# A decoder block in FP32 on one core: which parts of WK, WQ and WV are rounded before the first attention scores, and the order of the loads

### What does this kernel compute?

```python
x = layernorm(x + linear_attention(x))     # elu(q)+1, elu(k)+1, kv summed over the rows, @ Wp + bp
q = fp8_round(x)   @ fp8_round(W_Q) + b_Q  # 16 heads of 64
k = fp8_round(ctx) @ fp8_round(W_K) + b_K
v = fp8_round(ctx) @ fp8_round(W_V) + b_V
pattern = softmax(where(causal, q @ k.T / 8, -1000))
x = layernorm(x + (pattern @ v) @ W_O + b_O)
x = layernorm(x + moe(x))                  # 8 experts, top 2, silu(g) * v
```

### What does the change do?

The weights are rounded in six parts of 128 x 1024 (each of WK, WQ and WV in the half for pairs 0 to 3 and the half for pairs 4 to 7), not in twelve pieces of 128 x 512. The first halves of WK and WQ are rounded in the prologue. The other four parts, the rest of WO and V of pair 0 go into the first 22 units of round 0, one operation at a time. K and Q of pair 1 come between the first scores, not in front of them. ScalarE's rounding of WO comes after the first exponentials. The loads are issued in the order of use, each group with a semaphore of its own, and the raw weight parts have buffers of their own, most of them tiles that are free at that time.

```diff
+TABLE_FIRST = [(7 if job == ("V", 1) else n, *job) for n, *job in TABLE_OWN for job in [tuple(job)]]
...
-        self.table = sorted(TABLE_OWN * own + TABLE_TAIL * tail + TABLE_NEXT * ahead)
+        first = own and not tail
+        self.table = sorted((TABLE_FIRST if first else TABLE_OWN) * own + TABLE_TAIL * tail + TABLE_NEXT * ahead)
...
+PROLOGUE = ([("kv", t) for t in range(TT)] + [("q", 0), ("q", 1), ("vTk", 0), ("vTkWp", 0), ("y", 0), ("y", 1),
+                                               ("K", 0), ("x1T", 0), ("x1T", 1), ("Q", 0)])
+V0_SLOT = 5
+WEIGHT_PARTS = (("K", 0), ("Q", 0), ("V", 0), ("K", 1), ("Q", 1), ("V", 1))
+ROUND_STEPS = {0: (2, 0), 1: (2, 1), 2: (2, 2), 3: (2, 3), 4: (3, 0), 6: (3, 1), 8: (3, 2), 10: (3, 3),
+               11: (4, 0), 13: (4, 1), 15: (4, 2), 16: (4, 3), 17: (4, 4), 18: (5, 0), 19: (5, 1), 20: (5, 2), 21: (5, 3)}
+WO_REST = {5: 0, 7: 1}
...
-        wO_raw = PT[0].rearrange("p a b -> p (a b)").rearrange("p (a b) -> p a b", b=DIM)
-        stage_w = [prob[:, n * BUFS // 2:(n + 1) * BUFS // 2].rearrange("p a b -> p (a b)") for n in range(2)]
+        wO_raw = PT[3].rearrange("p a b -> p (a b)").rearrange("p (a b) -> p a b", b=DIM)
+        magic_s = view(0, DC, SEQ)
+        kv_flat = kv_s.rearrange("p a b -> p (a b)").rearrange("p (a k b) -> p a k b", a=2, k=DC)
+        raw_w = [prob[:, 0:2], prob[:, 2:4], kv_flat[:, 0], kv_flat[:, 1],
+                 x1_s.rearrange("p a b -> p (a b)").rearrange("p (k b) -> p k b", k=DC), q_s]
+        magic_w = [prob[:, 4:6], prob[:, 6:8]] + [magic_s] * 4
...
+            def load_raw(j):
+                name, n = WEIGHT_PARTS[j]
+                sp.dma_start(raw_w[j], raw_of[name][:, n * SEQ:(n + 1) * SEQ].rearrange("(c p) n -> p c n", p=P)).then_inc(s_wraw[j], 16)
+
+            sp.dma_start(wk, Wk.rearrange("(c p) n -> p c n", p=P)).then_inc(s_wkv, 16)
+            sp.dma_start(wv, Wv.rearrange("(c p) n -> p c n", p=P)).then_inc(s_wkv, 16)
+            sp.dma_start(xT_s, xT[:, 0:SEQ].rearrange("(c p) t -> p c t", p=P)).then_inc(s_xT, 16)
+            sp.dma_start(bkv_b[:, 0:DIM], bk.partition_broadcast(P)).then_inc(s_bkv, 16)
+            sp.dma_start(bkv_b[:, DIM:2 * DIM], bv.partition_broadcast(P)).then_inc(s_bkv, 16)
             sp.dma_start(wq, Wq.rearrange("(c p) n -> p c n", p=P)).then_inc(s_wq, 16)
             sp.dma_start(bq_c, bq.rearrange("(c p) -> p c", p=P), allow_slow_non_contiguous=True).then_inc(s_wq, 16)
-            load_transposed(0)
-            for w, dst in ((Wk, wk), (Wv, wv), (Wp, wp)):
-                sp.dma_start(dst, w.rearrange("(c p) n -> p c n", p=P)).then_inc(s_wlin, 16)
-            sp.dma_start(bkv_b[:, 0:DIM], bk.partition_broadcast(P)).then_inc(s_wlin, 16)
-            sp.dma_start(bkv_b[:, DIM:2 * DIM], bv.partition_broadcast(P)).then_inc(s_wlin, 16)
-            sp.dma_start(bp_b, bp.partition_broadcast(P)).then_inc(s_wlin, 16)
+            load_raw(0)
+            sp.dma_start(cst[:, :], consts).then_inc(s_const, 16)
+            sp.dma_start(cT_s, cT[:, 0:SEQ].rearrange("(c p) t -> p c t", p=P)).then_inc(s_cT, 16)
+            sp.dma_start(wp, Wp.rearrange("(c p) n -> p c n", p=P)).then_inc(s_wp, 16)
+            sp.dma_start(bp_b, bp.partition_broadcast(P)).then_inc(s_wp, 16)
             load_rows(0)
-            for n, (w, _, k, c) in enumerate(raw_w):
-                if n >= 4:
-
-                    sp.wait_ge(s_wcvt, n - 3)
-                sp.dma_start(stage_w[0][:, (n % 4) * 512:(n % 4) * 512 + 512],
-                             w[k * P:(k + 1) * P, c * 512:(c + 1) * 512]).then_inc(s_wraw[n % 4], 16)
+            load_raw(1)
+            sp.dma_start(bQ_c, bQ.rearrange("(c p) -> p c", p=P), allow_slow_non_contiguous=True).then_inc(s_bias, 16)
+            sp.dma_start(bK_c, bK.rearrange("(c p) -> p c", p=P), allow_slow_non_contiguous=True).then_inc(s_bias, 16)
+            sp.dma_start(bV_b, bV.partition_broadcast(P)).then_inc(s_bias, 16)
             sp.dma_start(wO_raw, WO.rearrange("(c p) n -> p c n", p=P)).then_inc(s_wo, 16)
             sp.dma_start(wg, WgT.rearrange("(c p) n -> p c n", p=P)).then_inc(s_wo, 16)
-            sp.dma_start(bQ_c, bQ.rearrange("(c p) -> p c", p=P), allow_slow_non_contiguous=True).then_inc(s_wo, 16)
-            sp.dma_start(bK_c, bK.rearrange("(c p) -> p c", p=P), allow_slow_non_contiguous=True).then_inc(s_wo, 16)
-            sp.dma_start(bV_b, bV.partition_broadcast(P)).then_inc(s_wo, 16)
             sp.dma_start(bO_b, bO.partition_broadcast(P)).then_inc(s_wo, 16)
+            load_raw(4)
+            wait_read(sp, prologue().number("vTk"))
+            load_raw(2)
+            load_raw(3)
+            wait_read(sp, prologue().number("y", 1))
+            load_raw(5)
             sp.wait_ge(s_const, 16)
...
+                if r.i == 0 and p == PAIRS // 2:
+                    pe.wait_ge(s_wcvt, 4)
...
+                    if r.i == 0 and u + 1 == V0_SLOT:
+                        product(prologue(), "V", 0)
...
-            pe.wait_ge(s_wq, 16 * 2)
-            for _, job, k in prologue().table:
+            for job, k in PROLOGUE:
                 if (job, k) == ("kv", 0):
-                    pe.wait_ge(s_wlin, 16 * 6)
+                    pe.wait_ge(s_wkv, 16 * 2)
+                elif (job, k) == ("q", 0):
+                    pe.wait_ge(s_wq, 16 * 2)
+                elif job == "vTkWp":
+                    pe.wait_ge(s_wp, 16 * 2)
+                elif (job, k) == ("K", 0):
+                    pe.wait_ge(s_wcvt, 1)
                 elif (job, k) == ("x1T", 0):
                     pe.wait_ge(s_cb, 3)
-                elif (job, k) == ("K", 0):
-                    pe.wait_ge(s_wo, 16 * 6)
                     pe.wait_ge(s_const, 16)
+                elif (job, k) == ("Q", 0):
                     pe.wait_ge(s_wscaled, 1)
-                    pe.wait_ge(s_wcvt, N_WRAW)
                 product(prologue(), job, k)
-            for u in range(0, LOOK, 2):
-                scores(prologue(), UNITS + u)
+            scores(prologue(), UNITS)
+            product(prologue(), "K", 1)
+            scores(prologue(), UNITS + 2)
+            product(prologue(), "Q", 1)
+            scores(prologue(), UNITS + 4)
...
-                    A(wOH, wO_raw, ACT.Copy).then_inc(s_wOH, 1)
...
+            act.wait_ge(s_wo, 16 * 3)
+            A(wOH, wO_raw, ACT.Copy).then_inc(s_wOH, 1)
...
+                    if r.i == 0:
+                        if u == V0_SLOT + 1:
+                            read(prologue(), "V", 0)
+                        if u in ROUND_STEPS:
+                            round_weights(*ROUND_STEPS[u])
+                        if u in WO_REST:
+                            wo_rest(WO_REST[u])
+
+
+            def round_weights(j, step):
+                name, n = WEIGHT_PARTS[j]
+                raw, magic = raw_w[j], magic_w[j]
+                rounded = rounded_of[name][:, :, n * SEQ:(n + 1) * SEQ]
+                if step == 0:
+                    ve.wait_ge(s_wraw[j], 16)
+                    wait_past(ve, s_wcvt, j, 1, 0)
+                    V.tensor_scalar(magic.bitcast(U32), raw.bitcast(U32), 0x7F800000, None, ALU.bitwise_and).then_inc(s_wexp, 1)
+                elif step == 1:
+                    ve.wait_ge(s_wexp, j + 1)
+                    V.tensor_scalar(magic, magic, 2.0 ** -6, 1.5 * 2.0 ** 20, ALU.max, ALU.mult).then_inc(s_wmag, 1)
+                elif step == 2:
+                    ve.wait_ge(s_wmag, j + 1)
+                    V.tensor_tensor(raw, raw, magic, ALU.add).then_inc(s_wadd, 1)
+                elif step == 3:
+                    ve.wait_ge(s_wadd, j + 1)
+                    V.tensor_tensor(rounded, raw, magic, ALU.subtract).then_inc(s_wcvt, 1)
+                else:
+                    ve.wait_ge(s_wcvt, j + 1)
+                    V.tensor_scalar(rounded, rounded, -1.0 / HD ** 0.5, None, ALU.mult).then_inc(s_wscaled, 1)
+
+            def wo_rest(half):
+                part = slice(half * PAIRS // 2, (half + 1) * PAIRS // 2)
+                ve.wait_ge(s_wOH, 1)
+                V.tensor_tensor(wOL[:, part], wO_raw[:, part], wOH[:, part].bitcast(F32), ALU.subtract).then_inc(s_wOL, 1)
+
+            r = prologue()
+            ve.wait_ge(s_bkv, 16 * 2)
+            read(r, "kv", 0)
+            read(r, "kv", 1)
+            k_feature(r, 0)
+            round_weights(0, 0)
+            read(r, "kv", 2)
+            k_feature(r, 1)
+            round_weights(0, 1)
+            read(r, "kv", 3)
+            k_feature(r, 2)
+            round_weights(0, 2)
+            k_feature(r, 3)
+            round_weights(0, 3)
             ve.wait_ge(s_const, 16)
             V.tensor_copy(ident_b[:, :], ident).then_inc(s_cb, 1)
             V.memset(ones_b[:, :], 1.0).then_inc(s_cb, 1)
             V.tensor_copy(tri_b[:, :], cst[:, C_TRI:C_TRI + P]).then_inc(s_cb, 1)
             V.tensor_scalar(neg_ident[:, :], ident, -1.0, None, ALU.mult).then_inc(s_negI, 1)
-            raw_bits, magic = stage_w[0], stage_w[1]
-
```

(131 more changed lines are left out.)

### What does the profiler show before the change?

The page is one execution under the profiler, slowest core; times in us unless marked ns, Lnnn a source line. Parts: engine busy times, 40 slices in busy tenths (PEclk is TensorE's granted clock), DMA queues, the critical chain, the costliest instruction groups (busy, mean ns, idle before and its releaser), DMA issues.

```text
span 1464.3 us, 27226 instructions
## 1 busy us (share of the span) xinstructions
PE 1286.8 (88%) x8124; PEld 924.3 (63%) x8200; DVE 1009.4 (69%) x3262; ACT 711.6 (49%) x1890; POOL 605.0 (41%) x858
## 2 busy tenths in 40 slices
PE   4389899899899899989989989986799999999980
PEld 3256576576576566567657656564588888888870
DVE  5778767767757867867876875768755555555556
ACT  1166746657656666665665664656322222222220
POOL 2135424433523533542542542422444444444434
PEclk9689999999999999999999999998899999999995
DMA  5300000001001000000000000066477666676747
GB/s 155 109 1 15 30 29 17 30 1 44 26 6 44 2 30 30 16 30 30 16 30 30 15 2 30 1 216 188 93 148 150 149 150 149 149 150 149 148 102 233
DMA packets 79947, 107.67 MB, mean 74 GB/s; under 512 B 12896, under 2 KB 49248, under 8 KB 79680
## 3 DMA queue, kind: packets, MB, share of 16 engines
q1 hardware_dynamic: 66176, 87.25, 21.1%
q0 software_dynamic: 13632, 18.69, 7.6%
HBM read 83.87 MB, written 22.05 MB: 72 GB/s over the span
## 4 chain that ended last, share of the span: by engine, by line
PE 66%; DVE 16%; ACT 9%; issue 6%; DMA 2%; SPq 1%; POOL 0%; DVEq 0%; POOLq 0%; ACTq 0%
PE PS L731 13%; PE PS L642 10%; PE PS L753 9%; PE PS L626 7%; PE PS L553 6%; ACT arena L823 5%; PE PS L616 4%; DVE arena L1053 3%; PE PS L543 2%; ACT w2H L799 2%; PE PS L745 2%; PE PS L514 2%; PE PS L488 2%; PE PS L480 2%; DVE w1H L1062 1%
## 5 line engine op out<-in xcount | busy, mean ns | idle before, releaser
L1433 POOL TENSOR_SCALAR arena<-arena 128x512 f32<-128x512 f32 (+3 forms) x512 | 278.1, 548 | 413.2 <-DVE arena L1058 409.9
L823 ACT ACTIVATE arena<-arena 128x512 f32<-128x512 f32 (+3 forms) x512 | 285.4, 558 | 158.6 <-DVE arena L1053 154.3
L1053 DVE CUSTOM_DVE_ANT_0 arena<-PS,cst 128x512 f32<-128x512 f32 (+3 forms) x512 | 243.9, 477 | 9.8 <-PE PS L616 9.6
L626 PE MATMUL PS<-cst,arena 128*128 128x128 f32 x1280 | 225.0, 289 | 19.1 <-ACT arena L842 10.5
L626 PEld LDWEIGHTS PS<-cst,arena 128*128 128x128 f32 x1280 | 142.4, 143 | 101.1 <-issue 46.8
L616 PE MATMUL PS<-w2H 64*128 64x512 f32 (+3 forms) x1536 | 189.7, 352 | 12.6 <-DVE arena L1053 12.2
L1470 POOL DMA_INDIRECT sum_rows<-arena,scatter_l x71 | 112.6, 1586 | 182.8 <-DVE arena L1331 160.4
L934 ACT ACTIVATE hT<-PS 128x512 f32<-128x512 f32 x71 | 42.5, 599 | 275.4 <-PE PS L745 275.4
L842 ACT ACTIVATE arena<-PS 128x512 f32<-128x512 f32 (+3 forms) x256 | 110.2, 431 | 112.3 <-PE PS L626 112.3
L616 PEld LDWEIGHTS PS<-w2H 64*128 64x128 f32 x1536 | 115.8, 187 | 77.3 <-DVE arena L1053 48.6
L642 PE MATMUL PS<-arena 128*64 128x512 f32 (+3 forms) x1024 | 156.0, 446 | 8.8 <-DVE w2H L968 8.2
(11 more groups left out here) (168 smaller groups left out, 2237.1 us busy)
## 6 DMA issues: line engine op xcount, KB each, us to landing
arena<-in_b SPq DMA_DIRECT2D x142, 256.0 KB, 4.3
arena<-in_xT SPq DMA_DIRECT2D x8, 512.0 KB, 3.8
arena<-in_cT SPq DMA_DIRECT2D x8, 512.0 KB, 4.7
arena<-in_x SPq DMA_DIRECT2D x8, 512.0 KB, 3.9
x_rows<-arena SPq DMA_DIRECT2D x8, 512.0 KB, 3.6
sum_rows<-arena SPq DMA_DIRECT2D x8, 512.0 KB, 4.1
arena<-in_W1T SPq DMA_DIRECT2D x1, 4096.0 KB, 24.2
arena<-in_W3T SPq DMA_DIRECT2D x1, 4096.0 KB, 16.4
```

Source lines behind the costliest of these rows:

```text
L626: last = nc.tensor.transpose(PS[:, 4 + e, j * P:(j + 1) * P], prob[:, u % BUFS, j * P:(j + 1) * P], ident)
L823: A(prob[:, b, 0:n], prob[:, b, 0:n], ACT.Exp, bias=smin[:, b:b + 1], scale=-1.0, accum_out=ssum[:, b:b + 1]).then_inc(a_e, 1)
L1053: V.tensor_tensor_reduce(prob[:, b, 0:n], PS[:, score_bank(r, u), 0:n], cst[:, C_MASK + SEQ - n:C_MASK + SEQ], 1.0, 3.0 * FAR, ALU.add, AL ...
L1433: G.tensor_scalar(prob[:, b, 0:n], prob[:, b, 0:n], sinv[:, b:b + 1], 1.0, ALU.mult, ALU.mult).then_inc(g_n, 1)
```

### How fast was the old version?

| | before |
|---|---|
| median of 3 runs | 1466.82 us (1464.46 to 1468.87) |
| the profiled execution's own time | 1466.12 us |
| its span | 1464.3 us |
| TensorE matmul busy | 1286.8 us (88%) |
| VectorE busy | 1009.4 us (69%) |
| ScalarE busy | 711.6 us (49%) |
| GpSimd busy | 605.0 us (41%) |

### What was predicted before the run?

VectorE was taken to bound the kernel until the first scores and in the loaded part of round 0, TensorE afterwards. First scores -28 us plus 12 us lost in round 0 gave -16 us: 1451 us, range 1441 to 1461.

### What happened to the run time?

The edit saved 0.97% of the run time.

The changed kernel took 1452.74 us (median of 6 runs, 1446.29 to 1455.05) against 1465.35 us for the kernel before in the runs beside it; the ratio is 0.9903, with a 95% interval of 0.9879 to 0.9926, so about 14 us are gone (12.6 us between the two medians). The profiled execution took 1452.53 us, its span is 1450.7 us.

What follows compares the result with a forecast made beforehand.

Steps and rivals of the forecast that it cites:

- the first scores 28 us earlier: Prologue: less VectorE work in front and earlier loads bring the first scores from 72.77 to 44 to 46 us.
- 12 us lost again in round 0: Round 0, about 75 to 110 us: moved work meets 10 us of idle time, VectorE becomes the bound, 12 us lost.
- putting work off: Prologue and round 0: 22.4 us of VectorE work leave the front, against a loss of 12 us in round 0.
- the loads and filled waits: Prologue: linear part starts at about 9 us, first roundings and reads fill waits; perhaps another 6 us.
- K and Q of pair 1 behind the first scores: Start of the scores: K and Q of pair 1 move behind the first scores, about neutral.
- 19.5 us of rounding, 2.28 us of WO and 0.7 us of V leave the front: Prologue on VectorE: two of six rounded parts stay; with WO's rest and one V read, 22.4 us leave.
- some 20 us of added work on VectorE: Round 0, first 22 of 64 units: four parts 17 us, WO's rest 2.3, V and scaling 1.
- The other side: Round 0: added operations break the row minimum to transposes chain (+24 us), front wins only 20 us: 1471 us; slower 0.05.

### Why was the prediction right, and where its sum was not?

Predicted were 1451 us (1441 to 1461), measured 1452.74. Both large terms had nearly the right size: the first scores 28 us earlier (measured 25.3), 12 us lost again in round 0 (measured 12.5). Inside the terms the shares were wrong: putting work off was priced at 10.4 us net and gave 5.0, the loads and filled waits at 6 us and gave 7.85. The two errors point opposite ways, so part of the closeness is luck.

The main cause: the first scores start at 47.4 us and not at 72.7, and half of that lead is lost again in round 0, most of it because VectorE took over the put-off rounding and is then busy 32.0 of 35 us (75 to 110 us) where it had been busy 25.0. With these four parts only copied there, and not rounded, the same stretch shows 28.4 us, and the time fell to 1446.57 us. Taking the change back piece by piece splits it. Z of pair 3 is the result of the fourth pair of heads, copied out of PSUM when the put-off work is done. Each row is the kernel of the row above with one more piece of the change:

| kernel | first scores, us | Z of pair 3, us | ratio to before |
|---|---|---|---|
| before | 72.70 | 135.66 | 1 |
| wider operations, raw parts in buffers of their own, the new order on VectorE and GpSimd | 70.37 | 133.53 | 0.9987 (0.9978 to 0.9996) |
| also loads in the order of use, each group with its own semaphore | 64.64 | 127.81 | 0.9956 (0.9942 to 0.9969) |
| also V of pair 0, the rest of WO, K and Q of pair 1 behind the first scores | 58.59 | 125.33 | 0.9951 (0.9936 to 0.9965) |
| also the four parts put off: the changed kernel | 47.41 | 122.82 | 0.9903 (0.9879 to 0.9926) |

Point by point:

- Predicted: 19.5 us of rounding, 2.28 us of WO and 0.7 us of V leave the front, 22.4 us in all. The work did leave, but the front lost only 17.2 us by it (6.05 + 11.2 in the table), and in that are K and Q of pair 1. This is the term that was too large. A part of 128 x 1024 takes 3.8 us (0.69 + 0.68 + 1.22 + 1.22 in round 0), so four parts are 15.2 us (the prediction put 17 on them in round 0, without a working); and some of the rounding had stood in waits of VectorE for the linear rows and for the first norm, which now are idle (2.97 us before the linear rows alone): when all four parts were put back, they cost 11.2 us.
- Predicted: round 0 loses 12 us, for some 20 us of added work on VectorE. It lost 12.5: by the table 8.7 with the four parts, 3.6 with V, WO, K and Q, and 0.2 with the rest. With the rounding of the four parts cut to one copy each, 12.5 us less work for VectorE (15.2 less four copies of 0.68), Z of pair 3 came 7.6 us earlier, of which 1.5 us are the fall of the clock told below. So work put into this stretch cost some 0.5 to 0.6 us per us, near the rate of the prediction.
- So putting work off was worth 5.0 us at Z of pair 3 (2.48 + 2.51), where the prediction's terms give 22.4 - 12 = 10.4.
- Predicted: loads in the order of use and filled waits give perhaps another 6 us. They gave 7.85 us at Z of pair 3, and round 0 took back only 0.2 of what they gave in front: 5.7 us the loads with their semaphores, 2.1 us the wider operations and the order on the engines. At Z of pair 3 this is the largest piece. With the old order but the new semaphores the first product started at 10.84 us (7.77 as changed) and the first scores 1.5 us late; with the joint wait for all linear weights and biases as well, at 15.18 and another 3.8 us late: the separate semaphores did more than the order.
- Predicted: K and Q of pair 1 behind the first scores are about neutral. The gap from the first scores to the first transposes grew from 7.2 to 9.9 us; they were not moved alone.
- The other side, 1471 us by a broken chain of units in which each added operation costs its whole length, did not come: the added operations cost less than their length.

What stays open is how much time the last step of the table is worth. By the ratios, putting off the four parts is 0.48% (7 us, and the intervals don't meet); by Z of pair 3 it is 2.5 us, or about 4 without the fall of the clock. In the two profiled executions it is 2.4 us at the last Z and 2.9 us at the end (spans of 1453.6 and 1450.7 us), so that the rest does not lie behind pair 3. It lies between executions: of the six runs of the changed kernel two took 1446.29 and 1447.49 us, the others 1452.53 to 1455.05, and the profiled one is of the latter. Why the two were faster is not known.

The Trainium skill, "VectorE: DVE Perf Modes", the section on the TRN2 errata, says that operations on SBUF pay a fixed cost per instruction. The trace agrees: two operations of 128 x 512 took 2 x 0.69 = 1.38 us, one of 128 x 1024 took 1.22.

### What carries over to other kernels?

Work taken out of a serial front is worth less than its duration wherever it stood in a wait, and it costs a large share of its duration again where it goes, even into an engine with a quarter of its time idle: price both ends. Look first at what the first instruction waits for: letting the first product wait for its own loads, and not for all linear weights and biases, moved the first scores by 3.8 us and Z of pair 3 by 3.7, and nothing had to be paid back; putting off four of the six parts moved Z of pair 3 by 2.5. (The times of those two kernels, 1455.41 and 1455.22 us, do not show the 3.7 us.) Count the lead at several moments (first scores, first result, fourth result, and once more a round later), since the end alone does not tell what was gained and what was lost.

### What did the hardware show that I had not expected?

Some of VectorE's operations are longer beside GpSimd's additions. VectorE's timeline of the changed kernel, first before GpSimd's first addition at 18.20 us, then while it adds to the context (24.62 to 29.1 us):

```profile
14.80 0.69 DVE L1178 TENSOR_SCALAR arena<-arena 128x1024 uint32<-128x1024 uint32 x1
...
16.34 0.69 DVE L1181 TENSOR_SCALAR arena<-arena 128x1024 f32<-128x1024 f32 x1
...
25.06 1.21 DVE L1178 TENSOR_SCALAR arena<-arena 128x1024 uint32<-128x1024 uint32 x1
26.31 1.10 DVE L1181 TENSOR_SCALAR arena<-arena 128x1024 f32<-128x1024 f32 x1
27.33 1.21 DVE L1048 SCALAR_TENSOR_TENSOR arena<-arena 128x512 f32<-128x512 f32 x1
```

The first two shapes take 0.69 and then 1.21 or 1.10 us; the third took 0.68 at 24.46 us, before the additions. In the kernel before, the norm (four operations) ran beside GpSimd's subtraction and took 2.88 us; in the changed kernel GpSimd is done by then, and the same four take 1.39 us (in the chain above, at 41.20 us):

```profile
56.13 2.88 DVE arena L1022 x4
```

It is not always VectorE that is longer. In round 0 of the changed kernel the first operation of a part took 0.72 us at 57.23 us, and GpSimd's multiplication of 128 x 512 beside it 1.21, where others of that shape took 0.70:

```profile
57.22 1.21 POOL arena L1512
```

The Trainium skill, "SBUF — State Buffer", section "Who interferes with whom", says that the two engines share a pair of ports, and that beside a VectorE instruction in a two-port mode whoever comes second waits for the whole instruction; the trace agrees in direction, and no run here took GpSimd's work away to show it alone.

In the profiled execution of the changed kernel the clock of TensorE fell in round 0, after waits for VectorE. The stretches (PE busy first, clock third from the end):

```profile
84.00:88.00 4.00, 2.31 (x20) 1.62 (x19) 2.91 (x10) 2.88 (x8) 0.74 (x2) 1.00 0.00 0
...
92.00:96.00 4.00, 2.53 (x8) 1.71 (x8) 4.00 (x13) 2.00 (x7) 1.07 (x3) 0.74 0.01 2
96.00:100.00 4.00, 4.00 (x22) 3.16 (x21) 2.57 (x7) 1.94 (x6) 0.69 (x1) 0.83 0.01 4
```

Eight matmuls of the next sequence's k and v took 3.25 us there and 1.89 us a little later:

```profile
94.59 3.25 PE L510 MATMUL PS<-arena 128*128 128x256 f32 x8
...
98.64 1.89 PE L510 MATMUL PS<-arena 128*128 128x256 f32 x8
```

With the old order of the loads the clock stayed at 1.00 in the same stretch, behind waits of the same length, and the eight took 1.89 us; so the 1.5 us by which the order brings the first scores forward were gone at Z of pair 2. But in that execution the clock fell later, and there they came back, 150.48 against 148.95 us at Z of pair 5:

```profile
146.00:148.00 2.00, 2.00 (x8) 0.81 (x9) 1.85 (x9) 1.69 (x7) 0.58 (x1) 0.54 0.00 0
148.00:150.00 2.00, 2.00 (x10) 0.75 (x8) 0.00 (x0) 0.00 (x0) 0.00 (x0) 0.60 0.00 0
```

The same is seen in the lead of the changed kernel behind round 0. It changes in steps of 0.6 to 1.7 us, seven up to the last Z, and in each of these stretches the granted clock is below 1.00 in one of the two executions or in both. Between Z of pairs 4 and 5 of the second round it grows from 12.8 to 14.4 us (first the kernel before, then the changed one):

```profile
264.20:278.18 13.98, 11.65 (x73) 6.02 (x73) 9.82 (x40) 8.07 (x23) 4.83 (x9) 0.88 0.00 1
...
251.37:263.79 12.42, 10.30 (x74) 5.79 (x73) 9.80 (x40) 8.07 (x24) 4.81 (x9) 1.00 0.00 1
```

Three rounds later it is the changed kernel that falls (0.88, against 1.00), and the lead shrinks from 15.9 to 14.3 us. So a moment read in one execution can hide or show 1.5 us that belong to the clock, which falls from 2.4 to 1.2 GHz for a while; what decides in which execution it falls is not shown.
